# Unused matmuls over 32 rows and 32 columns of the array in place of 128 and 128

**Trace summary.** The page is one execution under the profiler, slowest core; times in us unless marked ns, Lnnn a source line. Parts: engine busy times, 40 slices in busy tenths (PEclk is TensorE's granted clock), DMA queues, the critical chain, the costliest instruction groups (busy, mean ns, idle before and its releaser), DMA issues.

```text
span 732.5 us, 8209 instructions; the slowest of 8 cores (724.2 to 732.5 us)
## 1 busy us (share of the span) xinstructions
PE 667.4 (91%) x3042; PEld 326.9 (45%) x3042; DVE 419.2 (57%) x1075; ACT 246.8 (34%) x402; POOL 161.0 (22%) x165
## 2 busy tenths in 40 slices
PE   5889998999889979997999998999999998999886
PEld 3554442235565544443335575443422243443543
DVE  3883672357997894483358983423723464353642
ACT  1343152022452242352122542444466421221412
POOL 2141241003342241142003441000159410000010
PEclk9999996799999999999999999999999999999999
DMA  7997000000002000000000000000000000000000
GB/s 188 228 269 186 0 1 0 0 0 2 1 1 52 1 1 1 0 1 0 0 1 0 1 2 1 0 1 0 1 0 1 0 1 0 2 0 0 1 1 7
DMA packets 18648, 17.47 MB, mean 24 GB/s; under 512 B 8563, under 2 KB 15376, under 8 KB 18480
## 3 DMA queue, kind: packets, MB, share of 16 engines
q1 hardware_dynamic: 18608, 16.95, 9.0%
HBM read 16.82 MB, written 0.13 MB: 23 GB/s over the span
## 4 chain that ended last, share of the span: by engine, by line
PE 70%; DVE 20%; issue 3%; ACT 3%; POOL 2%; SPq 1%; DMA 1%; POOLq 0%; DVEq 0%; ACTq 0%
PE psum L321 6%; PE psum L988 4%; PE psum L1295 4%; PE psum L340 4%; PE psum L958 4%; PE psum L1280 3%; DVE arena L619 3%; PE psum L959 3%; PE psum L1993 3%; PE psum L2001 3%; PE psum L1994 3%; PE psum L1639 3%; DVE arena L620 2%; PE psum L527 2%; PE psum L1653 2%
## 5 line engine op out<-in xcount | busy, mean ns | idle before, releaser
L378 POOL TENSOR_TENSOR rstd<-var,minus_half 128x4 f32<-128x4 f32 (+1 forms) x41 | 37.3, 909 | 282.4 <-DVE var L358 262.3
L321 PE MATMUL psum<-picks_sb 128*128 128x512 bf16 (+1 forms) x394 | 88.9, 375 | 0.0
L656 POOL TENSOR_TENSOR arena<-arena 128x616 f32<-128x616 f32 x44 | 53.3, 1215 | 87.0 <-DVE arena L634 87.0
L321 PEld LDWEIGHTS psum<-picks_sb 128*128 128x128 bf16 x394 | 39.4, 101 | 38.3 <-issue 8.2
L587 ACT ACTIVATE arena<-arena 128x616 f32<-128x616 f32 x48 | 34.2, 716 | 56.2 <-DVE arena L620 56.2
L527 PE MATMUL psum<-consts_sb,arena 128*128 128x128 f32 x240 | 37.0, 287 | 14.7 <-POOL arena L656 14.5
L364 DVE TENSOR_SCALAR XN<-psum,mv,rstd 128x128 f32<-128x128 f32 x138 | 46.7, 401 | 4.6 <-POOL rstd L378 4.4
L347 DVE BATCH_NORM_STATS2 stats<-psum 128x6 f32<-128x128 f32 x138 | 31.1, 284 | 20.9 <-PE psum L328 20.5
L511 PE MATMUL psum<-arena,FA 128*128 128x308 f32 x128 | 42.6, 421 | 0.0
L1061 DVE TENSOR_TENSOR arena<-psum,arena 128x512 f32<-128x512 f32 x32 | 22.1, 692 | 35.6 <-PE psum L980 34.9
L619 DVE TENSOR_REDUCE arena<-psum 128x8 f32<-128x616 f32 x48 | 37.3, 776 | 7.8 <-PE psum L511 6.1
(11 more groups left out here) (379 smaller groups left out, 1143.5 us busy)
## 6 DMA issues: line engine op xcount, KB each, us to landing
l2w_sb<-in_w_dram SPq DMA_DIRECT2D x2, 1408.0 KB
blocks_sb<-in_blocks_dram SPq DMA_DIRECT2D x1, 2048.0 KB
l1w_sb<-in_W_dram SPq DMA_DIRECT2D x1, 2048.0 KB
we_sb<-in_We_dram SPq DMA_DIRECT2D x3, 512.0 KB, 10.6
XT<-in_x_dram SPq DMA_DIRECT2D x4, 256.0 KB, 4.2
l2w_sb<-in_w_dram SPq DMA_DIRECT2D x2, 512.0 KB
blocks_sb<-in_blocks_dram SPq DMA_DIRECT2D x1, 960.0 KB, 8.4
FC<-in_attn_mask_dram SPq DMA_DIRECT2D x4, 154.0 KB, 3.8
```

Source lines behind the costliest of these rows:

```text
L321: nc.tensor.matmul(dst, picks_sb[:, 0:P].bitcast(BF16), picks_sb[:, 0:dst.shape[-1]].bitcast(BF16), start=True, stop=True)
L378: nc.gpsimd.tensor_tensor(rstd[j][:, 0:n], var[j][:, 0:n], minus_half[:, 0:n], ALU.pow)\
L656: nc.gpsimd.tensor_tensor(w, w, row_inv[u % RING].unsqueeze(2).to_broadcast([P, HU, S2]), ALU.mult)\
```

**Starting point.**

| | us |
|---|---|
| median of 2 runs | 732.63 (731.21 to 734.05) |
| the profiled execution | 734.28 |
| its span on the slowest core (core 2) | 732.5 |
| spans of the eight cores | 724.2 to 732.5 |
| PE busy / weight loads / DVE busy | 667.4 / 326.9 / 419.2 |
| unused matmuls (line 321) busy | 88.9 |
| their weight loads busy | 39.4 |

**Reference program.**

```python
x = x + jnp.tanh(g_xattn[0]) * _L0_xattn_ref(_layernorm(x, axis=-1), ctx_1024, ...)
x = x + jnp.tanh(g_ffn[0]) * _L0_ffn_ref(_layernorm(x, axis=-1), ...)    # 16 experts, 2 chosen
x = x + jnp.tanh(g_xattn[1]) * _L1_xattn_ref(ctx_1024, ctx_1024, _layernorm(x, axis=-1), ...)
x = x + jnp.tanh(g_ffn[1]) * _L1_ffn_ref(_layernorm(x, axis=-1), ...)    # 8 experts, 2 chosen, limited capacity
x = x + jnp.tanh(g_xattn[2]) * _L2_xattn_ref(ctx_1024, _layernorm(x, axis=-1), ...)
x = x + jnp.tanh(g_ffn[2]) * _L2_ffn_ref(_layernorm(x, axis=-1), ...)    # 8 experts, 2 chosen
x = x + jnp.tanh(g_xattn[3]) * _L3_xattn_ref(_layernorm(x, axis=-1), ctx_1024, ...)
x = x + jnp.tanh(g_ffn[3]) * _L3_ffn_ref(_layernorm(x, axis=-1), ...)
```

**Change tried.** The unused matmuls take 32 rows of the same tile as weights, 32 columns wide, and write 32 partitions of the same bank. Their number, their places and the columns that they stream (512 or 256) stay.

```diff
+WARM_ROWS = 32
 PAIR_WARM, OWN_WARM, HALF_WARM = 13, 10, 10
...
             def pe_keep_warm(dst, n):
 
                 for _ in range(n):
-                    nc.tensor.matmul(dst, picks_sb[:, 0:P].bitcast(BF16), picks_sb[:, 0:dst.shape[-1]].bitcast(BF16),
-                                     start=True, stop=True)
+                    nc.tensor.matmul(dst[0:WARM_ROWS, :], picks_sb[0:WARM_ROWS, 0:WARM_ROWS].bitcast(BF16),
+                                     picks_sb[0:WARM_ROWS, 0:dst.shape[-1]].bitcast(BF16), start=True, stop=True)
```

**Effect.** New time over old: 1.0817, so slower.

The change made the kernel slower: 797.8 us median against 735.15 us for the kernel before in the same comparison; the ratio is 1.0817, 95% interval 1.0769 to 1.0864. The profiled execution took 796.4 us, its slowest core 794.6 us. By the ratio, that is 60 us on 733 us. Runs in which one die ran slower than the other, 3 of 11 of the changed kernel here, are left out of every ratio but count in the medians.

What follows compares the result with a forecast made beforehand. The prediction took short VectorE steps to set the chain where the change acts, with the unused matmuls streaming beside them. Direct saving 0 us, clock falls 20 us: 732.6 + 20 = 753 us; it predicted 752 us, range 728 to 785.

Steps and rivals of the forecast that it cites:

- nothing saved directly: At the 394 unused matmuls: same streamed columns, weight loads overlapped, so a direct saving of 0 us.
- small matmuls count for less: At the clock gate: matmuls over a sixteenth of the array count as less activity; slower by over 2%, chance 0.51.
- The rival: At the clock gate: only TensorE streaming is seen, clock record unchanged, 731 us; within 2%, chance 0.44.
- a sixteenth of the array: At the unused matmuls: whether driving this share counts as full activity could not be read from the rows.
- some five falls at 4 us each: Clock falls at the three groups of 22 and the last stages' norms, longest core: 20 us added.
- a cost that the sum had at 0: Unused matmuls' own time: expected unchanged, so the sum held only 20 us for clock falls.
- Each should still take about 375 ns: Each of the 394 unused matmuls, streaming 512 or 256 columns as before, was to keep its time.
- a chain of short VectorE steps: Where the change touches: the chain that ended last runs over VectorE while the unused matmuls stream, 88.9 us busy.
- the 20 us of the sum: The addition for clock falls on the longest core, in 732.6 + 20 = 753 us.
- a fall that outlasts dense work: Core 2 near 122 us: low clock despite busy TensorE, 6.8 us; weak sign of a gate weighing more than busy time.

**Why the prediction was right about the direction and wrong about the size.**

The main cause of the measured outcome, a kernel 8.2% slower: unused matmuls that feed only 32 of the 128 rows of the array do not hold TensorE's clock open. The time at the lower level (1.2 GHz) grew from 17 to 31 us a core to 171 to 199 us, and at that clock the unused matmuls themselves outlast the gaps that they were to fill. With 128 rows and 32 columns the ratio to the kernel before was 1.004; with 32 rows and 128 columns it was 1.080, with 32 and 32 it was 1.082.

- **Right: nothing saved directly.** The prediction took the same time for each matmul at the same clock. A group of 13 took 2.97 us with 128 rows and with 32, where the clock was open.
- **Right, at a chance of 0.51, little better than a toss: small matmuls count for less, and the kernel gets slower by over 2%.** The rival, that the chip's clock control only sees TensorE streaming, would have left the clock record as it was. From 84 to 104 us TensorE was busy for 19.38 of 20 us with the clock at 0.50 throughout. The Trainium skill, "TensorE: Matmul & The Clock Gate", Part 1, says that the monitor sets the clock "based on how busy the PE has been recently" and tells of the two levels, 1.2 and 2.4 GHz. The levels agree with the 0.50 and 1.00 of this trace; "busy" cannot be read here as the busy share of the profile, as the measurement decides. Rows alone do not explain that stretch, though: most of its work was useful matmuls over 128 rows, and why they did not open the clock is not shown.
- **Off: what it is that counts.** The prediction spoke of a sixteenth of the array. The number of cells does not decide: two shapes of a quarter of the array gave 1.004 and 1.080. Nor does the data: the full shape with zeros gave 0.998.
- **Wrong, the step that failed: "some five falls at 4 us each", 20 us.** The kernel lost 60 us. The cause behind the term was right, its size was not. Falls: a core had 15 to 19 stretches at the lower clock in place of 5 or 6, and some 160 us more at that level. The longest lay in the last stage (44.4 us on the slowest core), around the last group of 22 (23.9 us) and at norms ahead of a choice of experts (20.5 us, twice); the last of these places was not in the forecast. On the slowest core, useful matmuls were busy for about 42 us more (578.5 to 620.4 us), the unused ones for 28 us more (88.9 to 117.0 us), and the span grew by 62 us.
- **Wrong with it: a cost that the sum had at 0.** "Each should still take about 375 ns" held for the open clock only; the mean over all 394 was 455 ns. The prediction also had the unused matmuls run beside a chain of short VectorE steps, while 6% of the chain of the kernel before, 44 us, already ran through them; now it is 13%, 103 us. What they cost at the slow clock is shown by leaving them out altogether: that kernel has the low clock nearly as long (148 to 154 us) and is 2.9% slower than the kernel before, 21 us; those over 32 rows bring it to 8.2%, a difference of 0.0525 or 38 us, nearly two thirds of the loss. At most 28 of these 38 us are the unused matmuls taking longer than before; how the rest divides between the longer stretches of low clock and the place that the groups take in the chain at any clock is not shown.
- **That the 21 us lie close to the 20 us of the sum is luck.** They are the balance of 15 to 17 low stretches on useful work against what leaving out the unused matmuls gives back, and not five falls. The stated range ended at 785 us: the kernel without unused matmuls (755.82 us) lies in it, the one with them at half speed does not.
- **Not borne out: a fall that outlasts dense work as a sign of what the clock control weighs.** On core 2 of the kernel before, the clock stayed at 0.50 for 17.1 us of dense work over 128 and 48 rows (121.6 to 138.7 us), and the prediction took this for a weak sign. The clock record shows what it overlooked: from 106.4 us up to that fall the granted clock was 0.81. Core 1 has the same in the second round, 14.6 us at 0.81 and then 10.2 us at 0.50 (from 336.8 us). Cores 0 and 3 had 15.2 us at 0.81 and no fall behind it, so this is no explanation yet, and none of the runs gives one.

**What to carry to other kernels.**

Let a matmul that is there for the clock feed all 128 rows of the array: 32 rows did not hold the clock here, and rows in between were not tried. How many columns of weights it has and what its operands hold made no difference above half a per cent. Price it at the lower clock as well: where it doesn't do its work, it costs nearly twice its time in the very gap that it was to fill (10 of them took 4.45 us in place of 2.32), and was worse here (1.082) than none (1.029). To learn what such matmuls are worth, run the kernel without them: here those over 128 rows were worth 21 us, though 44 us of the chain that ended last ran through them.

**What the runs showed of the hardware that was not expected.**

- A matmul over 32 rows and one over 128 rows cost the same time at the same clock (13 in 2.97 us), and differ in what they do to the clock: 0.88 against 0.98 on the cores' mean.
- The number of weight columns, 32 or 128, hardly changed the clock: with 128 rows and 32 columns the cores had a mean clock of 0.965 to 0.985 (0.975 to 0.986 with 128 columns), with 32 rows 0.871 to 0.889 (32 columns) and 0.881 to 0.895 (128).
- Unused matmuls of zeros by zeros over 128 rows hold the clock open: 0.984 to 0.991.
- Without any unused matmuls the clock was low for 148 to 154 us, with those over 32 rows for 171 to 199 us. The number of low stretches is nearly the same (15 to 17 and 15 to 19), so it is mostly their length that grew: from 17.1 to 20.5 us near 84 us, from 31 or 34 us to 38 to 44 us in the last stage. Why they grew isn't shown; a slow group puts off the useful work behind it, which is a possible reason.
- TensorE busy for 19.38 of 20 us did not open the clock, though some 13 us of that time was fp32 work over 128 rows: transposes, matmuls with 16 streamed columns and, in the last 4 us, with 512.
- In the kernel before, both long stretches at 0.50 (17.1 and 10.2 us) came right behind some 15 us at a granted clock of 0.81.
